# Two elementwise steps, the product dt*u and the last addition of the output, on GpSimd instead of VectorE

### What does this kernel compute?

```python
x1 = x + h                                   # attention block: layer_norm, softmax over 16 heads, silu, out_w
xn = _layernorm(x1, ln_g, ln_b) * (1.0 + scale[:, None, :]) + shift[:, None, :]
x_in, z = jnp.split(einsum(xn, in_proj_w), 2, axis=-1)
u = silu(causal_conv(x_in) + conv_b)         # 512 channels
dt_r, B, C = jnp.split(einsum(u, x_proj_w), [64, 80], axis=-1)
dt = jax.nn.softplus(einsum(dt_r, dt_proj_w) + dt_proj_b)
def step(h, inp):                            # 64 steps in time, 512 channels x 16 states
    dA = jnp.exp(dt_t[:, :, None] * A)
    h = h * dA + (dt_t * u_t)[:, :, None] * B_t[:, None, :]
    y = jnp.einsum('bdn,bn->bd', h, C_t)
x_ssm = einsum((y + u * D_param) * silu(z), out_proj_w)
return x1 + gate[:, None, :] * x_ssm
```

### What was edited?

DVE no longer computes `stage[:, m % 2, 1] = stage[:, m % 2, 0] * u2[:, m]` right behind dt (units 40, 41, 49, 50). POOL does, behind its own `bu` of units 46, 47, 55 and 56. DVE no longer adds `x1_keep` to the gated output behind units 10 and 15; POOL does behind its units 15 and 20. The semaphores and the order of SP are as they were, and ACT gets one more wait before it overwrites u.

```diff
 ADD_AT = (53, 54, 59, 60)
+DTU_AT, OUT_ADD_AT = (46, 47, 55, 56), (15, 20)
...
+            def times_step(j, products, m):
+
+                products.taken(pool, f"DT{m}")
+                pool.wait_ge(u_ready, j * IC + (m + 1))
+                nc.gpsimd.tensor_tensor(stage[:, m % 2, 1], stage[:, m % 2, 0], u2[:, m], ALU.mult).then_inc(dtu_ready, 1)
+
+            def add_x1(tile, s, out_before):
+
+                pool.wait_ge(x1_loaded, tile * 16 + 16)
+                pool.wait_ge(y_emptied[s], out_before + 1)
+                part = gate[:, 2 * s:2 * s + 2]
+                nc.gpsimd.tensor_tensor(part, part, x1_keep[:, 2 * s:2 * s + 2], ALU.add).then_inc(out_ready, 1)
+
             def body(i, work):
                 for k in range(UNITS):
                     if work.scan:
                         times_b(i, work.last.front, k)
                         if k >= QD and k % QD == 0 and k // QD - 1 in POOL_C:
                             times_c(i, work.front, k // QD - 1)
+                    if work.middle and k in DTU_AT:
+                        times_step(i + 1, work.front, DTU_AT.index(k))
+                    if work.tail and k in OUT_ADD_AT:
+                        add_x1(i - 1, OUT_ADD_AT.index(k), y_taken_before_out(i))
                     if work.attention and k in ADD_AT:
                         add_out_b(i + 2, ADD_AT.index(k))
...
             def tanh_u(j, products, m):
                 products.taken(act, f"U{m}")
                 if not isinstance(j, int) or j > 0:
+                    act.wait_ge(dtu_ready, j * IC - (IC - m - 1))
...
-                products.taken(vec, f"DT{m}")
-                v.tensor_tensor(stage[:, m % 2, 1], stage[:, m % 2, 0], u2[:, m], ALU.mult).then_inc(dtu_ready, 1)
...
-                vec.wait_ge(x1_loaded, tile * 16 + 16)
                 vec.wait_ge(o_ready, tile * 2 + (s + 1))
                 part = gate[:, 2 * s:2 * s + 2]
                 v.tensor_tensor(part, yb[s][:].rearrange("p (s n) -> p s n", s=2), part, ALU.mult).then_inc(y_emptied[s], 1)
-                vec.wait_ge(y_emptied[s], out_before + 1)
-                v.tensor_tensor(part, part, x1_keep[:, 2 * s:2 * s + 2], ALU.add).then_inc(out_ready, 1)
```

### What did one profiled run look like?

One profiled execution on the slowest core, in us unless ns is written; L12 is line 12 of the kernel. 1 busy time (PEld: TensorE's weight loads), 2 busy tenths in 40 slices (PEclk: granted clock), 3 DMA queues, 4 the chain that ended last, 5 costly groups with the idle time before them and its releaser, 6 DMA issues.

```text
span 3165.1 us, 38458 instructions
## 1 busy us (share of the span) xinstructions
PE 2257.0 (71%) x10760; PEld 1013.2 (32%) x10760; DVE 2652.6 (84%) x3676; ACT 1601.0 (51%) x2836; POOL 1906.2 (60%) x1284
## 2 busy tenths in 40 slices
PE   3887686867868676686777768676786868766454
PEld 2443232333323333242333324233332333322121
DVE  2348979899797989979798897989989798998988
ACT  1456455455545546455554645555455554645432
POOL 0006666666656666655666666666665666667687
PEclk8888787877878778797877878887787877777765
DMA  4032222423313242323323322242331324233331
GB/s 125 8 95 53 63 51 68 107 60 86 80 47 73 60 107 67 80 59 70 77 60 86 87 62 51 69 105 60 86 80 47 73 60 105 62 80 80 79 74 33
DMA packets 167163, 227.63 MB, mean 72 GB/s; under 512 B 31264, under 2 KB 83520, under 8 KB 167040
## 3 DMA queue, kind: packets, MB, share of 16 engines
q1 hardware_dynamic: 167040, 226.41, 29.8%
HBM read 175.37 MB, written 50.99 MB: 72 GB/s over the span
## 4 chain that ended last, share of the span: by engine, by line
DVE 35%; PE 22%; issue 18%; POOL 11%; ACT 6%; DMA 4%; SPq 3%; DVEq 1%; ACTq 0%; POOLq 0%
DVE hp L837 15%; POOL bu L437 8%; DVE hp L846 6%; PE front L970 5%; DMA rep<-staged 4%; PE acc L1076 4%; PE front L1061 3%; DVE pre L804 3%; DVE u L813 2%; PE yb L1087 2%; PE front L983 2%; POOL hp L446 2%; ACT da L592 2%; SPq L335 2%; DVE stats L740 1%
## 5 line engine op out<-in xcount | busy, mean ns | idle before, releaser
L437 POOL TENSOR_TENSOR bu<-rep,b_rep 128x512 f32<-128x512 f32 x1024 | 1582.2, 1553 | 1055.0 <-DVE hp L837 781.4
L837 DVE TENSOR_TENSOR_SCAN hp<-da,bu 128x512 f32<-128x512 f32 x1024 | 1235.2, 1211 | 187.5 <-ACT da L592 165.7
L592 ACT ACTIVATE da<-rep,a_col 128x504 f32<-128x504 f32 x1024 | 695.5, 684 | 574.9 <-DVE hp L837 496.7
L1076 PE MATMUL acc<-hp,sel_red 128*32 128x512 f32 x2048 | 410.5, 886 | 379.9 <-DVE hp L846 379.8
L846 DVE TENSOR_TENSOR hp<-hp,c_rep 128x512 f32<-128x512 f32 x832 | 603.4, 726 | 0.4
L970 PE MATMUL front<-xm,w_in 128*128 128x512 f32 x512 | 312.7, 743 | 67.1 <-DVE prob L771 46.9
L998 PE MATMUL front<-mask_bias,sel_b 128*128 128x512 f32 x256 | 196.7, 860 | 164.0 <-DVE pre L804 94.0
L446 POOL TENSOR_TENSOR hp<-hp,c_rep 128x512 f32<-128x512 f32 x192 | 270.9, 1411 | 10.9 <-DVE hp L837 10.8
L1076 PEld LDWEIGHTS acc<-hp,sel_red 128*32 128x32 f32 x2048 | 47.6, 128 | 565.0 <-DVE hp L846 316.5
L1002 PEld LDWEIGHTS front<-kk,qh 32*64 32x64 f32 x2048 | 151.5, 172 | 140.3 <-issue 140.3
L1002 PE MATMUL front<-kk,qh 32*64 32x128 f32 x2048 | 192.7, 344 | 0.0
(11 more groups left out here) (111 smaller groups left out, 3156.4 us busy)
## 6 DMA issues: line engine op xcount, KB each, us to landing
rep<-staged SPq DMA_DIRECT2D x512, 256.0 KB, 6.6
staged<-stage SPq DMA_DIRECT2D x64, 512.0 KB, 2.9
xt<-in_x SPq DMA_DIRECT2D x16, 512.0 KB, 3.8
gate<-gate_rows SPq DMA_DIRECT2D x32, 256.0 KB, 4.0
xz<-in_x SPq DMA_DIRECT2D x16, 512.0 KB
x_rows<-xt SPq DMA_DIRECT2D x16, 512.0 KB, 4.8
x_keep<-x_rows SPq DMA_DIRECT2D x16, 512.0 KB, 4.6
out_x<-gate SPq DMA_DIRECT2D x16, 512.0 KB, 3.2
```

The lines of the kernel that those rows point to most:

```text
L437: nc.gpsimd.tensor_tensor(bu[:, k % BU_RING], rep4[:, c % 2, 1, q], b_rep[:, g], ALU.mult).then_inc(bu_ready, 1)
L592: nc.scalar.activation(seqs(da[k % 2][:])[:, :, 1:T], seqs(rep4[:, c % 2, 0, q])[:, :, 1:T], ACT.Exp, scale=a_col[:, u:u + 1]).then_inc(da ...
L837: v.tensor_tensor_scan(hp[:, k % HP_RING], da[k % 2][:], bu[:, k % BU_RING], 0.0, ALU.mult, ALU.add).then_inc(scanned, 1)
L1076: ins = t.matmul(acc[SD * q:SD * q + SD], sel_red[:], hp[:, (n * QD + q) % HP_RING], start=False, stop=(n % NG == NG - 1), tile_position=( ...
```

### How long did it take before?

| | |
|---|---|
| time before, median of 3 | 3166.57 us (3166.29 to 3169.25) |
| profiled execution, span | 3165.1 us |
| DVE busy | 2652.6 us, 84% |
| PE busy | 2257.0 us, 71% |
| POOL busy | 1906.2 us, 60% |
| ACT busy | 1601.0 us, 51% |
| chain that ended last | DVE 35%, PE 22%, issue 18%, POOL 11%, ACT 6%, DMA 4%, SPq 3% |
| `rep<-staged`, issue to landing | 6.6 us median, 512 DMAs of 256 KB |

### Did it help?

The edit cost 4.3% of the run time.

The changed kernel takes 3303.91 us (median of 4 runs, 3300.14 to 3314.1) against 3166.88 us before: ratio 1.0433, 95% interval 1.0415 to 1.0451, 137 us slower. That is above the forecast range.

What follows compares the result with a forecast made beforehand. The chain from chunk 1's product through SP's store and chunk 3's loads to POOL's unit 48 was taken to bound the kernel; 5.5 us later in 15 tiles (+83 us), other moves 0, gave 3250 us, range 3215 to 3290.

Steps and rivals of the forecast that it cites:

- 0 us a tile, between -1 and +2: Chunks 2 and 3 and the output additions, moved from DVE to POOL: gains and costs nearly cancel in each tile.
- The later product of chunk 1: At units 40 to 48, POOL finishes dt*u later, so store, chunk 3 loads and unit 48 come 5.5 us later: +83 us.
- The strongest way to end on the other side: POOL's lead of up to four units absorbs chunk 3's load; DVE's 6.5 us a tile counts: about 3065 us; faster 0.05.

### Why was the prediction wrong?

**The direction was right and the sum was not.** Forecast were 3250 us (3215 to 3290), 83 us of loss from a later load; measured were 3303.91 us, 137 us slower. The runs go back from the changed kernel to the one before in three steps and so split the 137 us: +88 for ScalarE's added wait, +78 for the later products of chunks 0 and 1, and about -30 for the rest.

**The largest part of the loss was not in the forecast: the added wait made ScalarE stand idle behind every jump back of its loop.** The change adds one wait to ScalarE, before it overwrites u, and so three instructions to its loop. ScalarE then issued nothing for about 8.6 us behind each of its 11 jumps back, 94.4 us in all, and TensorE (77.2 us of waits) and the scan waited for it. With that wait alone taken out, the kernel took 3215.74 us, 88 us less. The kernel before with an equally placed wait that is long met, and nothing moved, took 3246.96 us, 79 us more. Where the loop lies in ScalarE's instructions decides it, and not its length alone. Four one-column copies and a wait, run once ahead of the loop of the kernel before, made it 3243.63 us; a hundred such copies ahead of the loop of the changed kernel brought it down to 3222.02 us, with the longer loop kept. The instruction queue carried 151 packets in the three measured kernels with this idle time and 96 or 97 in the four without. That instructions are fetched again at each jump is read from these packets. The step that failed is the one that let everything but the product of chunk 1 nearly cancel, at "0 us a tile, between -1 and +2". It added up the operations that moved; the wait that the change adds to ScalarE has no term in the sum, and it cost 88 us.

The Trainium skill, "Runtime: NRT & Kernel Launch", section "Instruction fetch mechanics", says that most engines hold two blocks of 256 instructions and that a taken branch to a target outside them forces a fetch before execution goes on. These runs agree: a loop of 326 instructions shows the idle time or not, depending on where it starts. By an estimate from that page, a loop of up to 512 instructions can fit and one of over 256 may not, as its place decides. By a second estimate from its figure of 256, with one trace record taken as one instruction and a block put to end just behind record 700, the loops from 375 to 703 and from 380 to 705 touch three blocks and have the idle time. Those from 375 to 700 and from 476 to 804 touch two and do not.

**The later product of chunk 1 was forecast well.** The forecast said that SP stores chunk 1 and only then loads chunk 3, that unit 48, the first to read chunk 3, already waits for that load in 15 tiles, and that POOL would finish the product of chunk 1 5.5 us later, for +83 us. From dt of chunk 0 to the scan of unit 48 a tile took 24.82 us instead of 19.88 us, 4.9 us more. With the products of chunks 0 and 1 back on DVE (and ScalarE's wait out) the kernel took 3137.69 us against 3215.74 us, 78 us less, or 5.2 us in each of 15 tiles. POOL's sum of waits for the load went from 201.8 us back to 134.0 us.

**The gain from the other moves was put at 0 and was larger.** In that same run, with the products of chunks 2 and 3 and both output additions on POOL, the kernel was 30 us faster than the kernel before (ratio 0.99, 0.9873 to 0.9927), or 1.9 us a tile, more than the 1 us of gain that the band allowed. How it divides between these moves, and what the higher mean granted clock of TensorE (0.795 to 0.799 against 0.779 to 0.784) has to do with it, stays open. So even without ScalarE's idle time the centre of 3250 us would have been 34 us too high: that kernel took 3215.74 us, at the lower edge of the range.

**The strongest way to end on the other side**, that POOL's lead would absorb the later load and all of DVE's saving would count (3065 us), did not happen: the scan of unit 48 waited 9.13 us for POOL. DVE's busy time fell by only 52.2 us of the 104.8 us, as 45 us went back into its product with C, 726 ns before and 780 ns after. The forecast had no term for that either.

### What carries over to other kernels?

Before an operation leaves the busiest engine, look at what its result releases: here a store and a load that SP issues in order stood behind it on the critical path. Moving the two early products cost 78 us, and moving the two late ones and the output additions went with a gain of 30 us. Count instructions as well as operations: a wait that never waits, or setup code ahead of a loop, cost about 8 us of ScalarE's time at every jump back here. If an engine shows idle time released by "issue" behind the loop's line and the instruction queue moves more packets than before, remove redundant waits or pad ahead of the loop, and measure again.

### What was not expected of the hardware?

- A jump back costs ScalarE 7.9 to 8.9 us in three of the kernels here, and 0.18 to 0.20 us in the other four. Five more instruction packets are moved for each costly one. The loops of the other engines jump back in the same traces in 0.27 us or less.
- With a loop that starts at the 375th ScalarE record, the idle time is absent when the loop ends at record 700 and there when it ends at 703; with a start at 476 and an end at 804 it is absent. Where exactly the edge lies is not known.
- The moved float32 product of 128x512 takes POOL 1.26 to 1.76 us in the changed kernel, 1503 ns in the mean, against a mean of 1209 ns on DVE before.
- DVE's product with C takes mostly about 0.67 us and sometimes 1.4 us in the mean, and the long ones all run beside work of POOL. Most of those beside POOL's work are short, so what decides between the two stays open.
